# Attention's last step: values projected inside it, two buffers for probabilities and value outputs, output products in halves

**Trace summary.** One profiled execution on the slowest core, in us unless ns is written; L12 is line 12 of the kernel. 1 busy time (PEld: TensorE's weight loads), 2 busy tenths in 40 slices (PEclk: granted clock), 3 DMA queues, 4 the chain that ended last, 5 costly groups with the idle time before them and its releaser, 6 DMA issues. The chain is left out here.

```text
span 2797.9 us, 36809 instructions
## 1 busy us (share of the span) xinstructions
PE 2706.3 (97%) x13162; PEld 2239.4 (80%) x13162; DVE 1757.3 (63%) x2936; ACT 987.9 (35%) x2030; POOL 132.5 (5%) x141
## 2 busy tenths in 40 slices
PE   8998999999999999999999999999999987899999
PEld 5666788888788888878888888788888876688888
DVE  3777566666766666677666666776656666862221
ACT  4565333333333333342333333433333333542121
POOL 2221000000000000000000000000000000221110
PEclk9999999999999999999999999999999999999999
DMA  5321222222222222222222222222222214000000
GB/s 133 86 45 47 98 76 97 91 90 76 76 76 83 79 79 82 75 76 76 80 94 96 83 81 77 75 77 83 75 82 75 98 46 159 1 24 23 31 22 31
DMA packets 55463, 206.63 MB, mean 74 GB/s; under 512 B 6784, under 2 KB 7168, under 8 KB 53312
## 3 DMA queue, kind: packets, MB, share of 16 engines
q1 hardware_dynamic: 54976, 204.74, 22.5%
q10 hardware_dynamic: 384, 0.52, 0.1%
HBM read 196.85 MB, written 8.39 MB: 73 GB/s over the span
## 5 line engine op out<-in xcount | busy, mean ns | idle before, releaser
L853 PE MATMUL at_proj<-qr_xhi,at_whi 128*128 128x512 f32 x1536 | 616.3, 401 | 7.4 <-DVE qr_xlo L252 5.6
L855 PE MATMUL at_proj<-qr_xhi,at_wlo 128*128 128x512 f32 x1536 | 601.6, 392 | 0.0
L854 PE MATMUL at_proj<-qr_xlo,at_whi 128*128 128x512 f32 x1536 | 599.9, 391 | 0.0
L1012 ACT CAST at_ohi<-at_ov 128x512 fp32r<-128x512 f32 x128 | 75.0, 586 | 847.5 <-PE at_ov L1256 847.5
L853 PEld LDWEIGHTS at_proj<-qr_xhi,at_whi 128*128 128x128 f32 x1536 | 289.8, 189 | 64.0 <-issue 5.0
L855 PEld LDWEIGHTS at_proj<-qr_xhi,at_wlo 128*128 128x128 f32 x1536 | 289.1, 188 | 63.4
L854 PEld LDWEIGHTS at_proj<-qr_xlo,at_whi 128*128 128x128 f32 x1536 | 290.2, 189 | 56.5 <-issue 0.2
L1274 PE MATMUL at_out<-at_wohi,at_ohi 128*128 128x512 f32 x1008 | 311.5, 390 | 4.0 <-DVE at_wolo L1122 3.0
L1274 PE MATMUL at_out<-at_wohi,at_olo 128*128 128x512 f32 x1008 | 311.0, 390 | 0.0
L1274 PE MATMUL at_out<-at_wolo,at_ohi 128*128 128x512 f32 x1008 | 310.9, 390 | 0.0
L1129 DVE TENSOR_TENSOR h<-h,at_out 128x1024 f32 (+1 forms) x126 | 152.7, 1212 | 210.4 <-PE at_out L1274 210.4
(11 more groups left out here) (264 smaller groups left out, 3959.1 us busy)
## 6 DMA issues: line engine op xcount, KB each, us to landing
at_wstage<-in_w_qkv_dram SPq DMA_DIRECT2D x192, 512.0 KB, 3.6
at_ostage<-in_w_o_dram SPq DMA_DIRECT2D x128, 512.0 KB, 4.4
cv_x<-in_x_dram SPq DMA_DIRECT2D x32, 512.0 KB, 6.4
out_dram<-h SPq DMA_DIRECT2D x15, 512.0 KB, 2.6
fn_w_lo_raw<-in_w_t_dram SPq DMA_DIRECT2D x8, 512.0 KB, 10.1
fn_qka_lo_raw<-in_qka_t_dram SPq DMA_DIRECT2D x5, 512.0 KB, 11.3
fn_w_lo_raw<-in_dft_fwd_dram SPq DMA_DIRECT2D x4, 512.0 KB, 7.9
shared_raw<-in_a_route_dram SPq DMA_DIRECT2D x1, 544.0 KB, 3.5
```

The source lines that it names most:

```text
L853: pe.matmul(proj[:, j % 2, :], hi[:, w], x_hi[:, k, :], start=(k == 0), stop=False)
L854: pe.matmul(proj[:, j % 2, :], hi[:, w], x_lo[:, k, :], start=False, stop=False)
L855: last = pe.matmul(proj[:, j % 2, :], lo[:, w], x_hi[:, k, :], start=False, stop=(k == KT - 1))
```

**Starting point.**

| what | value |
|---|---|
| time, median of 3 runs | 2802.69 us (2798.47 to 2805.25) |
| the profiled execution, its own time | 2799.6 us |
| its span in the profile | 2797.9 us |
| TensorE (PE) busy | 2706.3 us, 97% |
| VectorE (DVE) busy | 1757.3 us, 63% |
| ScalarE (ACT) busy | 987.9 us, 35% |
| GpSimd (POOL) busy | 132.5 us, 5% |
| mean granted TensorE clock | 0.988 of full speed |
| TensorE busy in 2289.80 to 2298.00 us, the head of the last step | 2.15 of 8.20 us, granted clock 0.78 |
| in 2298.00 to 2308.00 us | 7.03 of 10.00 us, granted clock 0.67 |
| in 2308.00 to 2336.00 us | 24.93 of 28.00 us, granted clock 1.00 |

**Task.**

```python
h = conv_stage(x)                              # 16 x 128 x 1024
q, k, v = x @ Wq.T, x @ Wk.T, x @ Wv.T         # 32 query heads, 8 key/value groups, 128 wide
q, k = rope(q), rope(k)
p = softmax(q @ k.T / sqrt(128))               # each batch attends within its 128 rows
h = h + (p @ v) @ Wo.T
h = h + route_ffn(norm(h));  h = h + autocorrelation(norm(h));  h = h + last_ffn(norm(h))
```

**Change tried.**

- The step before the last projects five tiles for it instead of six, and turns no values. The last step runs two batches' scores, then projects its own values, turns them into the output bank (`out[:, 0, :]`) instead of `tp`, and then turns the first probabilities.
- Probabilities alternate between `probs` and the first weight staging buffer; the halves of the value outputs alternate between `o_hi`/`o_lo` and slices of the low half of the input rows (`x_lo`). ScalarE may so write the buffer of a batch one batch earlier.
- The 24 output products of a batch are made in two halves of two heads (12 products each); the second half of a batch comes after the values of the next one. The first half of batch 0 waits for two heads of `w_o` only.
- The orders of ScalarE and VectorE in the last step are written out anew; the first two batches' statistics for the next stage move to just ahead of the low half of the values.

The core of the diff:

```diff
@@ turn_v
+        if into is None:
+            into = self.b.tp
+            after(pe, self.plo_done, s * QB)
@@ attention_stage
+        probs_of = [probs, w_stage.buffers[0][:, 0:HEADS * P].rearrange("p (r k) -> p r k", k=P)]
+        o_hi_of, o_lo_of = [o_hi, rows.x_lo[:, 2, :]], [o_lo, rows.x_lo[:, 3, :]]
+        v_turned_in = out[:, 0, :]
@@ ScalarE
+                def last_step(s, n):
...
+                    split_o(s, 0)
+                    soft_of(0)
+                    split_o(s, 1)
+                    soft_of(1)
+                    pro.v_out(act, s)
+                    v_rows(s, v_turned_in)
+                    pT_out(n)
+                    split_o(s, 2)
+                    o_split_of(0)
+                    pT_out(n + 1)
+                    soft_of(2)
+                    split_o(s, 3)
+                    soft_of(3)
+                    o_split_of(1)
+                    pT_out(n + 2)
+                    o_split_of(2)
+                    pT_out(n + 3)
+                    o_split_of(3)
...
-                    if nxt:
+                    if nxt > 1:
                         pro.v_out(act, s + 1)
@@ VectorE
+                def last_step(qt, s, n):
...
+                    top_of(n, 0)
+                    low_o(s, 0)
+                    normalize(n, probs_of[0])
+                    top_of(n + 1, 1)
+                    low_o(s, 1)
+                    normalize(n + 1, probs_of[1])
+                    rows.stats(dve, stats_of, link, 0)
+                    rows.stats(dve, stats_of, link, 1)
+                    v_low(s, v_turned_in)
+                    p_low(n)
+                    o_split_of(0)
+                    top_of(n + 2, 2)
+                    p_low(n + 1)
+                    low_o(s, 2)
+                    normalize(n + 2, probs_of[0])
+                    top_of(n + 3, 3)
+                    low_o(s, 3)
+                    normalize(n + 3, probs_of[1])
+                    o_split_of(1)
+                    p_low(n + 2)
+                    rows.stats(dve, stats_of, link, 2)
+                    add(qt, n, 0, 0)
+                    o_split_of(2)
+                    p_low(n + 3)
+                    add(qt, n + 1, 1, 0)
+                    rows.stats(dve, stats_of, link, 3)
+                    o_split_of(3)
+                    rows.coefficients(dve, link)
...
+                    add(qt, n + 2, 2, 0)
+                    add(qt, n + 3, 3, 0)
@@ TensorE
+                def outputs_half(s, n, b, half):
...
+                    if half == 0:
+                        after(pe, olo_done, n + 1)
+                        if b == 0:
+                            after(pe, added, n)
+                        elif b >= 2:
+                            after(pe, added, n - 1)
+                    if b == 0:
+                        after(pe, wolo_done, s * HEADS + HEADS // 2 * (half + 1))
+                    for r in range(half * HEADS // 2, (half + 1) * HEADS // 2):
...
+                def last_step(qt, s, n, par):
...
+                    scores(s, n, par, 0)
+                    scores(s, n + 1, par, 1)
+                    pro.project(pe, qt, s, VALUES)
+                    after(pe, added, n)
+                    pro.turn_v(pe, s, ident, v_turned_in)
+                    turned(0)
+                    scores(s, n + 2, par, 2)
+                    after(pe, vlo_done, s + 1)
+                    values(n, 0)
+                    turned(1)
+                    scores(s, n + 3, par, 3)
+                    outputs_half(s, n, 0, 0)
+                    for b in range(1, QB):
+                        values(n + b, b)
+                        if b + 1 < QB:
+                            turned(b + 1)
+                        outputs_half(s, n + b - 1, b - 1, 1)
+                        outputs_half(s, n + b, b, 0)
+                    outputs_half(s, n + QB - 1, QB - 1, 1)
...
-                        if nxt:
+                        if nxt > 1 or j != VALUES:
                             pro.project(pe, qt + 1 if turn else qt, s + 1, j)
-                    if att:
-                        outputs(s, n + QB - 1, QB - 1, nxt)
-                    if nxt:
+                    outputs(s, n + QB - 1, QB - 1, nxt)
+                    if nxt > 1:
                         pro.turn_v(pe, s + 1, ident)
```

More of the change, by code:

```diff
@@ L856, in project, with turn_v @@
         last.then_inc(self.proj_done, 1)
-    def turn_v(self, pe, s, ident):
+    def turn_v(self, pe, s, ident, into=None):
         after(pe, self.vT_done, s + 1)
-        after(pe, self.plo_done, s * QB)
+        if into is None:
+            into = self.b.tp
+            after(pe, self.plo_done, s * QB)
         for b in range(QB):
-            last = pe.transpose(self.b.tp[:, b * D:(b + 1) * D], self.b.vT[:, b * P:(b + 1) * P], ident[:, :])
+            last = pe.transpose(into[:, b * D:(b + 1) * D], self.b.vT[:, b * P:(b + 1) * P], ident[:, :])
         last.then_inc(self.v_turned, 1)
@@ L993, in split_o, with soft @@
                     act.copy(wo_hi[:, r, :], o_stage[r % 2][:, :]).then_inc(wohi_done, 1)
-                def soft(n, b):
+                def soft(n, b, into=probs, free=0):
                     after(act, ntop_done, n + 1)
-                    after(act, pT_mm, n)
+                    after(act, pT_mm, n - free)
                     for r in range(HEADS):
-                        last = act.activation(probs[:, r, :], sc[b % 2][:, r * P:(r + 1) * P], ACT.Exp,
+                        last = act.activation(into[:, r, :], sc[b % 2][:, r * P:(r + 1) * P], ACT.Exp,
                                               bias=ntop[:, r:r + 1], scale=SCALE, accum_out=total[:, r:r + 1])
@@ L1007, in pT_out, with o_split, v_rows, soft_of @@
                     act.copy(pT_hi[:, :], tp[:, :]).then_inc(phi_done, 1)
-                def o_split(n):
+                def o_split(n, into=o_hi, free=0):
                     after(act, ov_mm, n + 1)
-                    after(act, out_mm, n)
-                    act.copy(o_hi[:, :], ov[:, :]).then_inc(ohi_done, 1)
-                def v_rows(s):
+                    after(act, out_mm, n - free)
+                    act.copy(into[:, :], ov[:, :]).then_inc(ohi_done, 1)
+                def v_rows(s, src):
                     after(act, v_turned, s + 1)
-                    act.copy(v_hi[:, :, :], tp[:, :].rearrange("p (b d) -> p b d", d=D)).then_inc(vhi_done, 1)
+                    act.copy(v_hi[:, :, :], src.rearrange("p (b d) -> p b d", d=D)).then_inc(vhi_done, 1)
+                def last_step(s, n):
+                    def soft_of(b):
+                        soft(n + b, b, probs_of[b % 2], 1 if b else 0)
+                    def o_split_of(b):
+                        o_split(n + b, o_hi_of[b % 2], 1 if b else 0)
+                    split_o(s, 0)
[16 more added lines that the diff above has]
+                    o_split_of(3)
                 def step(qt, g, par, att, nxt, turn):
@@ L1030, in split @@
                                     split_o(s, what[1])
-                    if att:
-                        v_rows(s)
+                    if not nxt:
+                        last_step(s, n)
+                        return
+                    v_rows(s, tp[:, :])
                     if turn:
@@ L1096, in top_of, with normalize @@
                     dve.tensor_scalar(ntop[:, :], top[:, :], -SCALE, None, ALU.mult).then_inc(ntop_done, 1)
-                def normalize(n):
+                def normalize(n, of=probs):
                     after(dve, exp_done, n + 1)
@@ L1101, in normalize, with v_low @@
                     after(dve, rtotal_done, n + 1)
-                    dve.tensor_tensor(probs[:, :, :], probs[:, :, :],
+                    dve.tensor_tensor(of[:, :, :], of[:, :, :],
                                       rtotal[:, :].rearrange("p (r a) -> p r a", a=1).to_broadcast([P, HEADS, P]),
                                       ALU.mult).then_inc(probs_done, 1)
-                def v_low(s):
+                def v_low(s, src):
                     after(dve, vhi_done, s + 1)
-                    dve.tensor_tensor(v_lo[:, :, :], tp[:, :].rearrange("p (b d) -> p b d", d=D),
+                    dve.tensor_tensor(v_lo[:, :, :], src.rearrange("p (b d) -> p b d", d=D),
                                       v_hi[:, :, :].bitcast(F32), ALU.subtract).then_inc(vlo_done, 1)
@@ L1114, in p_low, with o_split @@
                        .then_inc(plo_done, 1)
-                def o_split(n):
+                def o_split(n, lo=o_lo, hi=o_hi):
                     after(dve, ohi_done, n + 1)
-                    dve.tensor_tensor(o_lo[:, :], ov[:, :], o_hi[:, :].bitcast(F32), ALU.subtract).then_inc(olo_done, 1)
+                    dve.tensor_tensor(lo[:, :], ov[:, :], hi[:, :].bitcast(F32), ALU.subtract).then_inc(olo_done, 1)
                 def low_o(s, r):
@@ L1129, in add, with o_split_of @@
                     dve.tensor_tensor(hb, hb, part, ALU.add).then_inc(added, 1)
```

(44 more changed lines are left out.)

**Predicted.** TensorE limits the steady steps, left alone; in the last step it idles during softmax. The walk through the new orders gave 8 us less, minus 1 us for the clock: 7 us less, 2795.7 us, range 2791.5 to 2800.

**Outcome.** The edit hardly moved the run time (-0.34%).

The changed kernel takes 2792.46 us (median of 5 runs, 2789.8 to 2797.21) where the kernel before takes 2804.34 us (median of 5 runs, 2798.47 to 2805.67). The ratio is 0.9966 with a 95% interval of 0.9955 to 0.9976, so 7 to 13 us less.

What follows compares the result with a forecast made beforehand.

Steps and rivals of the forecast that it cites:

- The gaps of the last step: Last step: TensorE idles while softmax runs, having no projections to fill in; about 16 us lost of 45.5 us.
- The head start of the last scores, 4 us: End of the step ahead: without the values' projection and turned values, last scores start near 2285.9 instead of 2289.8.
- the sum of 8 us: Whole last step, before any clock loss: last product at 2327.6 against 2335.5, 8 us less.
- The new wait of the step ahead, 2.9 us: Step ahead: last output products, no longer covered by the projection, wait for the bank-freeing addition, 2277.4 to 2280.3.
- The last step itself, 41.7 us: Last step: first values at 12.4 us, output halves at 14.8 and 20.5, then TensorE never short, end at 41.7.
- The clock, 1 us: Last step, idling between 7 and 15 us: clock may fall, first half up to 2.5 us more; 1 us taken.
- The other side, 2805 us: Clock falls early, stays low through VectorE's chain; projection and two halves at half speed: no gain or slightly more, 2805 us.

**Why the time went that way, and where the prediction was right or wrong.**

**The main cause of the outcome.** In the last step TensorE no longer waits, between the output products of one batch and those of the next, until ScalarE and VectorE have split the value outputs, and it starts the first ones when two of the four heads of `w_o` are split. The output products are made in halves, the values of the next batch come between the halves, and a second buffer lets ScalarE and VectorE split those while the second half still reads the first. In the kernel before, 31.07 us pass from the first output product to the last addition; after the change, 26.49. Of these 4.6 us, 3.2 are the waits between the batches, 1.6 the clock, which is at its full level for the first output products instead of the lower one, and 0.9 the scores of the last batch, which now stand ahead; a new wait for the last heads of `w_o` takes 1.4 us back.

The stretch from the last values of the step ahead to the last addition took 59.9 us before the change, and 52.9 and 51.3 us in two traces of the changed kernel. With the products put back in one piece, everything else of the change kept, it was 61.4 us, and the time was that of the kernel before (ratio 1.0004, 0.9994 to 1.0013). Half of that loss, 5.3 of the 10.1 us against the second trace, is that the first products then come 19.8 us behind the last scores, because the new order of VectorE splits the last heads of `w_o` late; the kernel before had them at 15.6 us. With one buffer for the value outputs the stretch was 56.6 us. With all of this and the projection put back into the step ahead it was 54.9 us: 5.0 us less than before, of the 7.0 and 8.6 us of the two traces.

The rest is the moved projection: 2.0 us of the first trace's 7.0 us, and 3.6 us of the second trace's 8.6 us. With the projection moved and nothing else changed, the stretch was 58.7 us, 1.2 us less than before, since the first output products then came 17.5 us behind the last scores instead of 15.6. Together with the halves it is nearly free in the last step: the first output products come 14.5 us behind the scores although 5.5 us of projection stand ahead of them.

**The gaps of the last step: right.** The prediction counted four waits of 1.5 to 3.1 us, smaller ones and the slow products behind them as about 16 us lost. The waits were there, 11.5 us with a fifth of 1.0 us, and most went: 4.0 us are left (0.8, 2.1 and 1.1). After the change TensorE is busy 36.9 of the 41.0 us from the first scores to the last addition, 5.5 of them with the projection, where it was busy 35.0 of 46.7.

**The head start of the last scores, 4 us: wrong by a misreading.** The prediction had the first of them at 2289.8 us before. It is at 2288.94; 2289.8 lies in the middle of them. Its own terms did not add up to 4 us either: 5.5 us of projection and 0.4 us of turned values less 2.9 us of wait are 3.0 us. The forecast for after the change, 9.0 us behind the last value products of the step ahead, is what the second trace of the change shows (9.02). So the head start is 3.0 us, not 4 (1.35 us in the first trace, where the clock fell). The end of the step was read rightly, so the sum of 8 us did not suffer: what the head start had too much, the last step had too little.

**The new wait of the step ahead, 2.9 us: right.** The step's last output products wait for the addition that frees their bank. The profile shows 2.62 us of idle time; from the last value product to the first of them pass 3.00 us instead of 0.23.

**The last step itself, 41.7 us: close.** First values 12.4 us behind the first scores by the prediction and 12.2 measured, first output products 14.8 and 14.5, second half 20.5 and 19.8, last product 41.7 and 41.0. Counted from the true first scores the step took 46.6 us before, not 45.5, so it became 5.6 us shorter where 3.8 were forecast. The values did wait 2.1 us for their low half on VectorE, behind the statistics (TensorE's wait for `at_vlo`), as forecast; what moving the statistics would bring was not tried.

**The clock, 1 us: in the wrong place.** The prediction took 1 us off its 8 for a granted clock that falls once more between 7 and 15 us of the last step. It did not fall: it is 1.00 there in both traces of the change. In the first trace it fell in the step ahead, behind the new wait of 2.62 us, where the prediction had no loss, and cost 1.6 us: the 24 output products took 7.19 us instead of 5.56. In the second trace, and in three experiments with the same wait (the projection moved alone, the products in one piece, one buffer for the value outputs), it did not fall behind it; what decides it is open. Without that fall the stretch became 8.6 us shorter. So the 7.0 us of the first trace agree with the forecast of 7 in part by luck: a loss of 1.6 us in a place where none was forecast stands for the 1 us forecast elsewhere. The Trainium skill, in "TensorE: Matmul & The Clock Gate", section "What's actually happening", says that the default state is throttled and that activity releases it, and calls the release run-variable, the same kernel having run a different number of slow products at its start from run to run. Here it is the fall that varies: one of five traces with an equal wait has it.

**The total.** Forecast were 7 us less and 2795.7 us; measured were 2792.46 us, and a ratio that stands for 7 to 13 us. The two traces of the change show 7.0 and 8.6 us in the two steps. Both lie inside the interval. The 12 us between the two medians (9.8 us with the kernel run again) are more, and what lies beyond the two steps was not found; the code behind them takes as long in both kernels (461.1 us to the end of the span before, 461.3 and 460.7 after). Start times of the same instruction, ahead of any changed code, differ by 4.5 us between the traces, and the kernel before has the earliest of them: I take the rest to be such differences, but no run shows it.

**The other side, 2805 us,** with the clock low from the projection through two halves, did not come: all 24 products of the projection ran at 0.23 us each. The clock was low up to the first output products where the gap stayed empty: 0.78 before the change, and 0.63 with the projection put back into the step ahead. With the projection in the gap it was 1.00 in the two traces of the change, with one buffer for the value outputs and with the addition put ahead of the split, and 0.93 and 0.90 where the products in one piece still waited 5.3 and 3.0 us for `w_o`. So in these traces filling the gap also kept the clock up.

**What stays open.** The second buffer for probabilities, the moved statistics and the new orders of ScalarE and VectorE were not tried by themselves. With the projection put back they and the halves together left the first output products where they were (15.57 us against 15.60), and so brought nothing up to there but the scores of the last batch, done ahead; with the projection moved, the same products come at 14.5 us with the buffers, the orders and the halves, at 17.5 us with none of them, and at 19.8 us with the buffers and the orders but without the halves. So the orders pay only together with the halves, and were not taken apart further.

**What to carry to other kernels.**

Where one engine's output passes through two others before it may use it again, split the work that hides this and put the short product of the next round between the halves; give the result a second buffer, or the halves gain only an earlier start (here 5.3 us of the change hang on it). Filling a gap with work taken from a busy stretch pays only what the busy stretch can then give up: look for what that work used to hide there (here an addition that frees a bank, 2.6 us), and swap the order on the other engine if it shortens the wait (here the addition put ahead of the low half of the last value outputs, 1.2 us). The Trainium skill says in "Perfetto Trace Analysis", section "Optimization Strategy", that stretches with different limits may be interleaved and that the gaps on the limiting engine are to be traced to their semaphores; the waits here, traced so, led to the last heads of `w_o`, to the split of the value outputs and to the addition.

**What the runs showed of the hardware.**

- The changed kernel, with a wait of 2.62 us on TensorE in two executions, ran products behind it at the lower clock in one (granted clock 0.84 over 10.65 us) and all of them at full clock in the other (1.00 over 9.02 us). One trace isn't enough to price such a wait.
- A wait costs more than its idle time says. With one buffer for the value outputs the three waits of 1.46, 1.46 and 1.53 us sum to 4.45 us, and the stretch over the last two steps grew by 5.3 us. Around the first of them, two products start at 2309.26, the next ones at 2311.33: 2.07 us apart instead of 0.45, so 1.62 us lost, and the first pair behind the wait takes 0.56 us to the next one instead of 0.45, another 0.1.
- Code that is the same in all kernels reached the step ahead's last values at 2276.94 to 2281.42 us in the eight traces. Spans of single executions can't tell differences below that, 4.5 us; a stretch between two marks can.
